# Turning rows by DMA in a quantised feed-forward stage, with a third pair of PSUM banks, and another order of a later tail

**Trace summary.** The page is one execution under the profiler, slowest core; times in us unless marked ns, Lnnn a source line. Parts: engine busy times, 40 slices in busy tenths (PEclk is TensorE's granted clock), DMA queues, the critical chain, the costliest instruction groups (busy, mean ns, idle before and its releaser), DMA issues. The chain is left out here.

```text
span 1214.7 us, 21175 instructions
## 1 busy us (share of the span) xinstructions
PE 994.5 (82%) x7200; PEld 539.7 (44%) x7295; DVE 659.6 (54%) x1267; ACT 610.4 (50%) x1037; POOL 639.3 (53%) x646
## 2 busy tenths in 40 slices
PE   5732899999579987898999899979879999899910
PEld 3310344444235554554555555434335555455500
DVE  4998888888568866455665652556311111111225
ACT  3697588887558976676756564221112222222200
POOL 1110232323128986896978599344625351898155
PEclk9875899999758999999989999989889999999955
DMA  9311601111199510210110020533766563988257
GB/s 349 131 69 69 251 33 52 63 42 63 22 313 394 193 23 18 54 21 4 36 36 1 2 53 18 163 85 129 262 176 174 154 200 107 270 270 251 70 169 255
DMA packets 130968, 153.22 MB, mean 126 GB/s; under 512 B 82064, under 2 KB 87952, under 8 KB 129872
## 3 DMA queue, kind: packets, MB, share of 16 engines
q1 hardware_dynamic: 111760, 98.13, 26.3%
q0 software_dynamic: 12224, 42.74, 10.6%
q10 hardware_dynamic: 6912, 11.41, 2.6%
HBM read 81.71 MB, written 55.85 MB: 113 GB/s over the span
## 5 line engine op out<-in xcount | busy, mean ns | idle before, releaser
L1737 DVE TENSOR_REDUCE mid_mx<-mid_psM 128x1 f32<-128x512 f32 x256 | 168.2, 683 | 39.9 <-PE mid_psM L1122 38.3
L1575 ACT ACTIVATE routed_place<-mid_psS 128x512 f32<-128x512 f32 x256 | 148.2, 600 | 65.7 <-PE mid_psS L1133 64.5
L1437 POOL TENSOR_TENSOR routed_place<-routed_place 128x512 bf16<-128x512 f32 x161 | 169.6, 1082 | 6.3 <-ACT routed_place L1575 6.3
L2004 POOL TENSOR_TENSOR routed_place<-routed_place 128x3840 bf16<-128x3840 f32 (+1 forms) x22 | 107.3, 4888 | 34.1 <-DMA routed_place<-in_w2T 34.0
L709 PE MATMUL first_psG<-first_wgv,first_hqT 128*128 128x512 bf16 x481 | 113.1, 386 | 11.0 <-ACT ffn_sg L774 9.6
L2209 DVE TENSOR_TENSOR moe_hT<-moe_psH,moe_hT 128x256 bf16<-128x256 f32 x40 | 17.0, 425 | 184.8 <-ACT moe_hT L2175 184.8
L1122 PE MATMUL mid_psM<-mid_KT,routed_place 96*128 96x512 bf16 x256 | 106.3, 419 | 8.4 <-DVE mid_mx L1737 4.8
L1133 PE MATMUL mid_psS<-routed_place,mid_KT 98*128 98x512 bf16 x256 | 100.5, 396 | 4.1 <-ACT routed_place L1575 3.3
L2109 PE MATMUL moe_psA<-routed_place,routed_xin 128*128 x480 | 84.6, 327 | 13.5 <-POOL routed_place L2006 5.8
L2181 ACT ACTIVATE moe_y<-moe_psY 128x512 f32<-128x512 f32 x40 | 23.9, 597 | 136.6 <-PE moe_psY L2129 136.6
L2129 PE MATMUL moe_psY<-routed_place,moe_hT 128*128 (+1 forms) x340 | 84.4, 392 | 3.7 <-DVE moe_hT L2210 2.5
(11 more groups left out here) (297 smaller groups left out, 2108.7 us busy)
## 6 DMA issues: line engine op xcount, KB each, us to landing
tokens_sorted<-mid_hT SPq DMA_DIRECT2D x12, 1024.0 KB, 13.8
experts_out<-moe_y ACTq DMA_DIRECT2D x40, 256.0 KB, 2.2
routed_place<-in_w1T POOLq DMA_DIRECT2D x12, 704.0 KB, 5.7
routed_place<-in_w3T POOLq DMA_DIRECT2D x12, 704.0 KB, 6.9
first_raw<-in_w_gvT SPq DMA_DIRECT2D x4, 2048.0 KB, 22.5
experts_out<-mid_hT SPq DMA_DIRECT2D x8, 1024.0 KB, 13.9
first_raw<-in_whole SPq DMA_DIRECT2D x1, 6200.0 KB, 17.2
routed_place<-in_w2T POOLq DMA_DIRECT2D x12, 512.0 KB, 7.8
```

What stands on the lines that cost most here:

```text
L1437: pool.tensor_tensor(E_lo[n % 3][:, c0:c1], E[n % 3][:, c0:c1], E_hi[n % 3][:, c0:c1], ALU.subtract).then_inc(s_elp, 1)
L1575: act.activation(E[n % 3][:, j * CH:(j + 1) * CH], psS[q % 3][:], ACT.Exp, scale=HEAD_SCALE).then_inc(s_e, 1)
L1737: dve.tensor_reduce(mx[:, G % 2, h, i:i + 1], psM[n % 2][:], AX.X, ALU.max, negate=True).then_inc(s_mx, 1)
L2004: last = eng.tensor_tensor(r.wlo[:, slot, at], r.w[:, slot, at], r.whi[:, slot, at], ALU.subtract)
```

**Old kernel.**

| what | value |
|---|---|
| median of 3 runs | 1220.76 us (1220.15 to 1221.7) |
| the profiled execution | 1216.33 us, span 1214.7 us |
| TensorE / VectorE / ScalarE / GpSimd busy, whole span | 82% / 54% / 50% / 53% |
| one step of the quantised stage, between stores of two pieces (192.50 and 204.46 us) | 11.96 us |
| busy from 192 to 204 us: TensorE / VectorE / ScalarE / GpSimd | 11.63 / 10.25 / 9.85 / 3.94 us |
| granted TensorE clock, 180 to 300 us | 1.00 |
| granted TensorE clock, 777 to 893 us | 0.93 |
| the load of 6200 KB of packed weights, issue to landing | 17.2 us |

**Reference program.**

```python
def _act_quant(x):
    scale = QB / jnp.maximum(jnp.max(jnp.abs(x), axis=-1, keepdims=True), EPS)
    q = jnp.clip(jnp.round(x * scale), -QB - 1, QB) / scale
    ...
h = x * jax.lax.rsqrt(jnp.mean(x * x, axis=-1, keepdims=True) + EPS) * w_norm
gv = _bitlinear(h, w_gv)               # 512 -> 2 x 2048, both operands quantised
value, gate = jnp.split(gv, 2, axis=-1)
u = value * jax.nn.silu(gate)
out = _bitlinear(u, w_out)             # 2048 -> 512, both operands quantised
...
scores = jax.nn.softmax(t @ gate_w.T, axis=-1)     # fourth block
weights, indices = jax.lax.top_k(scores, TOP_K)    # 2 of 16 experts for each token
```

**Patch.** The rounded u is turned by DMA transposes in two halves, issued from SyncE's queue, straight from SBUF to SBUF. The two PSUM banks that held the turned u become a third pair for gate and value. The load of packed weights, before in two transfers, goes in 12, one a step, and so the semaphores of the pieces change. The last batch's tail has another order on TensorE, ScalarE and VectorE. Cut to its core:

```diff
-        hqT, psG = k.hqT, k.psG
+        hqT, psG = k.hqT, k.psG + [c.ps(f"psG{i}", [P, D]) for i in (4, 5)]
+        pair = lambda q, n: (n + q) % 3
...
-        psU = c.ps("psU", [P, HC, P], BF16)
...
-            sp.dma_start(flat[:, PIECE:(EARLY + 1) * PIECE], io.whole[:, 0:EARLY * PIECE]).then_inc(s_in, 16)
-            sp.wait_ge(s_wout, 2)
-            sp.dma_start(flat[:, (EARLY + 1) * PIECE:(PIECES + 1) * PIECE], io.whole[:, EARLY * PIECE:]).then_inc(s_in_rest, 16)
-            for i in range(PIECES):
+            whole(0)
+            whole(1)
+            for s in range(NT):
+                for h in range(2):
+                    sp.wait_ge(s_uq, 2 * s + 1 + h)
+                    if s >= 2:
+                        sp.wait_ge(s_o_ps, s - 1)
+                    sp.dma_start_transpose(uT[:, s % 2, h * 8:(h + 1) * 8, :],
+                                           uq[:, s % 2, h * 8 * P:(h + 1) * 8 * P]).then_inc(s_uT[s % 2], 16)
+                if 2 <= s < PIECES:
+                    if s == 2:
+                        sp.wait_ge(s_wout, 2)
+                    sp.wait_ge(s_hi, s - 1)
+                    whole(s)
+                i = s - FIRST - 1
+                if not 0 <= i < PIECES:
+                    continue
                 sp.wait_ge(s_lo, i + 1)
...
-                    for half, ready, bank in ((1, s_gate_ps, 2 * (n % 2)), (0, s_val_ps, 2 * (n % 2) + 1)):
+                    for half, ready, bank in ((1, s_gate_ps, 2 * pair(q, n)), (0, s_val_ps, 2 * pair(q, n) + 1)):
-                        pe.wait_ge(s_sg if half else s_u, 4 * s + max(n - 1, 0))
+                        pe.wait_ge(s_sg if half else s_u, 4 * s + max(n - 2, 0))
...
             def step(...):                                       # TensorE
                 if not first and not last:
                     pe.wait_ge(s_hqT, s)
                     wide(s, q, (0, 1))
-                if not first:
-                    turn_u(s - 1, 1 - q, second)
                 if not last:
                     wide(s, q, (2, 3))
...
             def step(...):                                       # ScalarE
                 if not last:
                     silu(s, q, (0, 1), first)
-                if not first:
-                    turned_u(s - 1, 1 - q)
...
             prep(last, 0)                                        # TensorE, the last batch's tail
-            prep(last, 1)
             unit(last - 1, 4, psW)
             logits(last, 0)
+            prep(last, 1)
+            unit(last - 1, 5, psS[0])
+            logits(last, 1)
             prep(last, 2)
-            logits(last, 1)
+            unit(last - 1, 6, psS[1])
+            logits(last, 2)
             prep(last, 3)
-            unit(last - 1, 5, psS[0])
-            logits(last, 2)
+            unit(last - 1, 7, psS[2])
             logits(last, 3)
-            unit(last - 1, 6, psS[1])
-            unit(last - 1, 7, psS[2])
...
             rows_hi(last, 1)                                     # ScalarE
+            up_read(last - 1, 4)
             prepared(last, 1)
-            up_read(last - 1, 4)
             rows_hi(last, 2)
             prepared(last, 2)
+            up_read(last - 1, 6)
...
             normed(last, 1)                                      # VectorE
+            silu(last - 1, 4)
             rows_lo(last, 1)
-            silu(last - 1, 4)
             normed(last, 2)
+            silu(last - 1, 5)
             rows_lo(last, 2)
             normed(last, 3)
-            silu(last - 1, 5)
+            silu(last - 1, 6)
             rows_lo(last, 3)
...
-            silu(last - 1, 6)
             dve.wait_ge(s_route, CHANCES)
```

More of the change, by code:

```diff
@@ L637, in quantised_ffn @@
         s_sc2, s_mag, s_uq = c.sem("u_scale"), c.sem("u_rounded"), c.sem("uq")
-        s_uT_ps, s_uT = c.sem("uT_ps"), c.sem("uT")
+        s_uT = [c.sem(f"u_turned{i}") for i in range(2)]
         s_o_ps, s_x = c.sem("out_ps"), c.sem("x_written")
         s_dve0, s_dve = c.sem("vector_order_before"), c.sem("vector_order")
-        s_in, s_hi, s_lo, s_out = c.sem("pieces_loaded"), c.sem("pieces_hi"), c.sem("pieces_lo"), c.sem("pieces_stored")
-        s_in_rest = c.sem("rest_of_pieces_loaded")
+        s_in = [c.sem(f"pieces_loaded{i}") for i in range(2)]
+        s_hi, s_lo, s_out = c.sem("pieces_hi"), c.sem("pieces_lo"), c.sem("pieces_stored")
         flat = k.raw[:].rearrange("p c n -> p (c n)")
         flat16 = flat.bitcast(BF16)
-        FIRST, EARLY = 2, 2
+        FIRST = 2
         block = ctx.enter_context(nc.Block())
@@ L649, in _, with whole @@
         def _(sp):
-            sp.dma_start(flat[:, PIECE:(EARLY + 1) * PIECE], io.whole[:, 0:EARLY * PIECE]).then_inc(s_in, 16)
-            sp.wait_ge(s_wout, 2)
-            sp.dma_start(flat[:, (EARLY + 1) * PIECE:(PIECES + 1) * PIECE], io.whole[:, EARLY * PIECE:]).then_inc(s_in_rest, 16)
-            for i in range(PIECES):
+            def whole(i):
+                sp.dma_start(flat[:, (i + 1) * PIECE:(i + 2) * PIECE],
+                             io.whole[:, i * PIECE:(i + 1) * PIECE]).then_inc(s_in[i % 2], 16)
+            whole(0)
[15 more added lines that the diff above has]
+                    continue
                 sp.wait_ge(s_lo, i + 1)
@@ L711, in wide, with narrow @@
                         last.then_inc(ready, 1)
-            def turn_u(s, q, first):
-                if not first:
[L715 to L722, removed]
+            def narrow(s, q, first, use):
                 pe.wait_ge(s_wout, 2)
-                pe.wait_ge(s_uT, 2 * s + 2)
+                pe.wait_ge(s_uT[q], 32 * use)
                 if not first:
@@ L729, in narrow, with step @@
                 last.then_inc(s_o_ps, 1)
-            def step(s, q, first=False, second=False, more=True, last=False):
+            def step(s, q, use, first=False, second=False, more=True, last=False):
                 if not first and not last:
@@ L741, in step @@
                 if not first:
[L742 to L746, removed]
+                    narrow(s - 1, 1 - q, second, use)
+            step(0, 0, 0, first=True)
+            step(1, 1, 1, second=True)
+            step(2, 0, 1)
             with pe.Fori(1, NT // 2 - 1) as j:
                 for q in (1, 0):
-                    step(2 * j + 2 - q, q)
-            step(NT - 1, 1, more=False)
-            step(NT, 0, last=True)
+                    step(2 * j + 2 - q, q, j + 1)
+            step(NT - 1, 1, NT // 2, more=False)
+            step(NT, 0, NT // 2, last=True)
         @block.scalar
@@ L773, in silu @@
                         act.wait_ge(s_u, 4 * s)
[L774 to L779, removed]
+                    act.activation(sg[:, n % 2, :], psG[2 * pair(q, n)][:], ACT.Silu, scale=fx[:, q:q + 1]).then_inc(s_sg, 1)
             def round_u(s, q):
@@ L791, in round_h, with upper @@
                                bias=k.round[:, 0:1]).then_inc(s_hm, 1)
[L793 to L796, removed]
+            def upper(i, q, use, first=False):
+                act.wait_ge(s_in[q], 16 * use)
+                if not first:
                     act.wait_ge(s_lo, i)
@@ L799, in upper, with step @@
                                ACT.Copy).then_inc(s_hi, 1)
-            def step(s, q, first=False, second=False, more=True, last=False, piece=None, begin=False):
+            def step(s, q, first=False, second=False, more=True, last=False, piece=None, use=1, begin=False):
                 if not last:
                     silu(s, q, (0, 1), first)
-                if not first:
-                    turned_u(s - 1, 1 - q)
                 if not last:
@@ L815, in step @@
                 if piece is not None:
-                    upper(piece, begin)
+                    upper(piece, q, use, begin)
                 if not last:
@@ L823, in _ @@
             step(3, 1, piece=1)
-            act.wait_ge(s_in_rest, 16)
-            step(4, 0, piece=2)
+            step(4, 0, piece=2, use=2)
             act.wait_ge(s_norms, 1)
@@ L828, in _ @@
                 for q in (1, 0):
-                    step(2 * j + 2 - q, q, piece=2 * j - q)
-            step(NT - 3, 1, piece=PIECES - 1)
+                    step(2 * j + 2 - q, q, piece=2 * j - q, use=j + 1 - q)
+            step(NT - 3, 1, piece=PIECES - 1, use=PIECES // 2)
             step(NT - 2, 0)
@@ L865, in gate @@
                     dve.wait_ge(s_sg, 4 * s + n + 1)
-                    dve.scalar_tensor_tensor(u[:, q, n * D:(n + 1) * D], psG[2 * (n % 2) + 1][:], fx[:, q:q + 1],
+                    dve.scalar_tensor_tensor(u[:, q, n * D:(n + 1) * D], psG[2 * pair(q, n) + 1][:], fx[:, q:q + 1],
                                              sg[:, n % 2, :], ALU.mult, ALU.mult).then_inc(s_u, 1)
@@ L1715, in _ @@
             read_logits(TB * last + 3)
-            up_read(last - 1, 6)
             act.wait_ge(s_route, SHIFTED)
```

**Estimate beforehand.** The prediction took TensorE and VectorE as both near full in the quantised stage, with VectorE setting the step after the change. It summed 1220.8 - 9 (quantised stage) - 3 (last batch's tail) = 1209 us, range 1199 to 1219.

**After the run.** The kernel now needs 0.96% more time.

The changed kernel takes 1229.16 us (median of 5 runs, 1227.85 to 1231.89), the kernel before 1220.15 us (5 runs, 1214.93 to 1221.7). The ratio on record is 1.0096, with a 95% interval of 1.0074 to 1.0118: it is slower, by about 1%. The two medians are 9.0 us apart. The profiled execution took 1229.39 us, its span is 1227.8 us; that of the kernel before took 1216.33 us, near the low end of its runs, so the two spans are 13.1 us apart.

A forecast was written before the change was run, and what follows sets the result against it.

The forecast's parts named there:

- The waits removed: Quantised step: without ScalarE's 1.94 us copies the third SiLU comes early, ending VectorE's 0.78 us wait; h rounding starts at 200.13.
- VectorE sets the step: about 11.4 us: Quantised stage: TensorE needs only about 10.6 us, so VectorE bounds the step, 11.4 instead of 11.96; 8 us over 14 steps.
- 1 us more in the first steps: First steps of the quantised stage: about 1 us gained beyond the 8 us of the 14 full steps.
- The DMA turn: Between rounded u and narrow product: lands 3.1 us after issue, second half about 1 us before it is wanted.
- The rival that it named for the slower side: Quantised steps: DMA turns take over 6 us, narrow product late every step, about 1228 us; chance of slower 0.10.
- The tail: Last batch's tail, attention stage: new order brings routing choices some 4 us earlier; TensorE's clock may fall; 3 us kept.
- The sum: Whole kernel: 1220.8 less 9 us for the quantised stage and 3 for the tail, 1209 us.

**Why the prediction was wrong.**

It forecast 1209 us, with a range from 1199 to 1219, and the kernel took 1229.16, where the kernel before took 1220.15. The main cause of the measured outcome is a collision that the change set off in each of 12 steps of the quantised stage: GpSimd's subtraction of the packed weights now starts 0.05 us before VectorE's rounding of h, and the rounding stands until the subtraction is over. The rounding takes 2.76 us instead of 0.43, the step 13.44 us instead of 11.96, and the stage ends 20.4 us later. With the subtraction made to wait for the rounding, and nothing else changed, the same kernel took 1204.83 us, where the kernel before took 1215.23 on that chip, and its stage ended 25.0 us earlier. With the subtraction put ahead of the rounding in the kernel before, that kernel took 1226.26 us there.

How so small a shift could do this is seen in the two orders. The subtraction waits for VectorE's third product of gate and value in a step. Before, that product was late: VectorE waited 0.78 us for the SiLU. So ScalarE's part of rounding h was over (at 201.57) when the product ended (at 201.66), and VectorE went straight on to its own part, 0.20 us ahead of GpSimd. The change brought the product forward to right behind the scale. Now VectorE has to wait 0.20 us for ScalarE's part after the product, and GpSimd, which waits for the product alone, starts first. "SBUF — State Buffer" of the Trainium skill, in the section "Who interferes with whom", says that a VectorE instruction in a mode that uses two ports shares them with GpSimd, and that whichever starts first holds them for its whole instruction. The traces agree: the rounding ended 0.28 us after the subtraction's end in one kernel and 0.29 us in the other, though it began 0.05 us after its start in the first and 1.59 us after it in the second. For the other order they agree in part: where the rounding began first, it had 0.23 us to run when the subtraction started, and the subtraction took 2.63 us, only 0.08 to 0.10 more than elsewhere.

Point by point:

- **The waits removed: right.** The prediction said that without the copies on ScalarE the third SiLU of a step would come early, and ScalarE's rounding of h right behind the scale. So it was: the SiLU began at 203.71, the scale at 205.09, the third product at 205.19 and ScalarE's rounding at 205.29. The prediction took this as the gain and did not ask what else it releases.
- **"VectorE sets the step: about 11.4 us": the step that failed.** VectorE does set the step, but the estimate kept every VectorE instruction at its old length while GpSimd's subtraction moved against one of them. The rounding of h stayed at 0.43 us in that estimate and took 2.76; the step was 13.44 us. With the subtraction behind the rounding it was 11.43 us in three steps and 11.54 or 11.55 in the others: the gain was there, 0.41 to 0.53 us a step where 0.56 was forecast. How much of it the turned rows bring, and how much the third pair of banks, was not tested apart.
- **1 us more in the first steps: missed.** The fourth rounding of h, the first one beside a subtraction, came at 165.81 us, against 165.71 before: no gain. TensorE waited 3.12 us just ahead of the first narrow product, which then took 5.93 us at a granted clock of 0.50 (141.8 to 146 us), where it took 3.62 at 1.00 before, and VectorE waited 2.07 us for it. This was so with the subtraction behind the rounding too (6.14 us), so it is not the collision's.
- **The DMA turn: right but for the end.** It lands 3.2 us after its issue, estimated from 3.1. With the subtraction behind the rounding, no step from 180 to 300 us waited for it. Behind the last tile no other product fills the time: there the last narrow product began 5.23 us after VectorE began to round u, where it began 4.25 us after that in the kernel before. The prediction did not count this, about 1 us. The rival that it named for the slower side, turns of over 6 us and a time of 1228 us, came close to the measured time by luck: its cause did not happen.
- **The tail: right in its way, too small in its size.** 3 us were kept for the new order of the last batch's tail; put alone into the kernel before it gave a ratio of 0.9942 (0.9924 to 0.996), about 7 us. The choices came 9.0 us earlier, not 4, and the lower clock behind TensorE's longer wait took 2.2 us back.
- **The sum.** The quantised stage was put at -9 us and gave +20.4. The tail was put at -3; the stretch from the end of the stage to the first expert product gave -7.15 in the changed kernel, 6.5 of it behind the last batch's third projection. Together that is +13.3 us in the profiled executions; the medians of all runs lie 9.0 us apart.
- **A second cost that comes with the collision.** TensorE waits 2.29 to 3.34 us for the long rounding in each of the 12 steps. In two of them, with a wait of 2.69 us each, its granted clock then fell to 0.50, which is 1.2 instead of 2.4 GHz, and each lasted about 1 us more; why in these two is not shown. With the subtraction behind the rounding, TensorE waited 0.66 to 0.79 us there, and the granted clock was 1.00 from 180 to 300 us.

**What to carry to other kernels.**

When a change brings an instruction forward, list who waits for it, on all engines, and ask what their work will now run beside; an engine that was off the path can cost more than the wait that was removed. Where GpSimd reads and writes SBUF beside such a VectorE rounding that the path needs, let GpSimd wait for that instruction's own semaphore and not for an earlier one that happens to come late enough. A sum of old durations holds only as long as the order of the engines against each other holds.

**What the runs showed of the hardware.**

The search for the largest magnitude (2.29 us) and the product with an operand from PSUM (0.75 us) took the same time with GpSimd's subtraction beside them as without it, while the f32 to bf16 rounding (0.43 us) stood for all that was left of it: not every VectorE instruction collides. The loser is not always VectorE: where the rounding began first, the subtraction took 2.63 us instead of 2.53 to 2.55. In both orders the loser ended 0.13 to 0.15 us sooner than if it had begun only at the other's end: the rounding, 0.43 us alone, ended 0.28 to 0.29 us after the subtraction. A wait of 4.97 us on TensorE was followed by 24 matmuls in 7.50 us, with a granted clock of 0.50 in the first 4 us; the same group after a wait of 1.97 us took 5.34 us (23 matmuls recorded), at a granted clock of 1.00.
